# A recurrent FFN in two half-step-shifted waves, the first duo of each transposed ahead of its silu

### What is the reference?

```python
def step(h, _):                          # 30 times
    h = h + 0.01 * jnp.tanh(h)
    h = h * jax.nn.sigmoid(h)            # silu
    h = _layernorm(h, ln_w, ln_b)
    h = jnp.einsum('bsc,dc->bsd', h, W) + b
    return (h, None)
...
x = x + _L0_gnn_ref(_layernorm(x, axis=-1), L0_gnn_adj, adj, L0_gnn_weight, L0_gnn_bias)
x = x + _L0_ffn_ref(_layernorm(x, axis=-1), L0_ffn_ln_w, L0_ffn_ln_b, L0_ffn_W, L0_ffn_b)   # the scan of step
```

### What was edited?

The loop is turned from stages over four duos into 31 rounds, in which wave 0 (duos 0, 1) does step r and wave 1 (duos 2, 3) finishes step r - 1 and begins step r. In each wave the first duo (0 and 2) is transposed first: TensorE transposes H and tanh(H) into the same PSUM bank, where they add up; silu reads that and writes g_t directly, ready for the product, and TensorE transposes g_t back into PSUM, where VectorE takes the statistics. The second duo (1 and 3) has its sum H + T made by GpSimd and keeps the transpose and the copy. VectorE makes no sums; the roots of the two waves are no longer interleaved. The results that go through ScalarE and GpSimd are now graphs 2 and 6.

```diff
--- before.py
+++ after.py
@@ -93,11 +93,11 @@
 WARM_BEFORE_STEPS = 10
 
 
-BY_ACT = (3, 5)
-PRODUCTS = (0, 3, 5, 1, 2, 4, 7, 6)
-
-SUM_BY_DVE = (1, 2)
-SUM_BY_PE = (0, 3)
+BY_ACT = (2, 6)
+
+
+TURNED_FIRST = (0, 2)
+SUM_BY_POOL = (1, 3)
 
 N_WEIGHT_DMAS = 2
 H_BANKS = 4
@@ -179,13 +179,12 @@
         y_ps = [duo_bank(b) for b in Y_BANK]
         gt_ps = [duo_bank(j) for j in range(DUOS)]
         mm_ps = [duo_bank(DUOS + j) for j in range(DUOS)]
-        u_ps = gt_ps
         beside_ps = [ps[:, j, DUO * P:(DUO + 1) * P] for j in range(DUOS)]
 
         def result_ps(g):
 
             j, e = divmod(g, DUO)
-            return beside_ps[j] if e == 1 else mm_ps[j][:, 0]
+            return beside_ps[j] if g in BY_ACT else mm_ps[j][:, e]
 
         wt_ps = ps[:, 2, 0:P]
         bt_ps = ps[:, 3, 0:P]
@@ -295,11 +294,16 @@
             for j in range(PER_WAVE, DUOS):
                 with_bias(j)
 
-            pool.wait_ge(b_raw_ready, 1)
-            for j in range(DUOS):
+            def with_last_bias(j):
+                if j == 0:
+                    pool.wait_ge(b_raw_ready, 1)
                 pool.wait_ge(x1_ready[j], 1)
                 nc.gpsimd.tensor_tensor(x1b[:, j], x1[:, j], b_raw[:].unsqueeze(1).to_broadcast([P, DUO, P]),
                                         ALU.add).then_inc(x1b_ready[j], 1)
+
+            def add_tanh(i, j):
+                pool.wait_ge(tanh_ready[j], i + 1)
+                nc.gpsimd.tensor_tensor(U[:, j], H[:, j], T[:, j], ALU.add).then_inc(sum_ready[j], 1)
 
             def add_bias(i, g):
                 j, e = divmod(g, DUO)
@@ -308,10 +312,18 @@
                 nc.gpsimd.tensor_tensor((o_sb if final else H)[:, j, e], V[:, j, e],
                                         x1b[:, j, e] if final else b_row[:], ALU.add).then_inc(biased[g], 1)
 
+            add_tanh(0, 1)
             pool.wait_ge(b_row_ready, 1)
-            for i in range(STEPS):
-                for g in BY_ACT:
-                    add_bias(i, g)
+            for r in range(STEPS + 1):
+                if 0 < r < STEPS:
+                    add_tanh(r, 1)
+                if r > 0:
+                    add_bias(r - 1, 6)
+                if r < STEPS:
+                    add_tanh(r, 3)
+                    add_bias(r, 2)
+                if 0 < r <= DUOS:
+                    with_last_bias(r - 1)
 
 
         @block.scalar
@@ -361,10 +373,14 @@
                         act.wait_ge(biased[g], i)
                 nc.scalar.activation(T[:, j], H[:, j], ACT.Tanh, scale=1.0 / HSCALE).then_inc(tanh_ready[j], 1)
 
+            def silu_turned(i, j):
+
+                act.wait_ge(sum_ready[j], i + 1)
+                nc.scalar.activation(g_t[:, j], gt_ps[j], ACT.Silu, scale=1.0 / HSCALE).then_inc(silu_ready[j], 1)
+
             def silu(i, j):
                 act.wait_ge(sum_ready[j], i + 1)
-                source = u_ps[j] if j in SUM_BY_PE else U[:, j]
-                nc.scalar.activation(G[:, j], source, ACT.Silu, scale=1.0 / HSCALE).then_inc(silu_ready[j], 1)
+                nc.scalar.activation(G[:, j], U[:, j], ACT.Silu, scale=1.0 / HSCALE).then_inc(silu_ready[j], 1)
 
             def copy_gt(i, j):
                 act.wait_ge(turned[j], i + 1)
@@ -378,12 +394,24 @@
                 act.wait_ge(root_op[w], root_ops(FIRST_STEP + i))
                 nc.scalar.activation(V[:, j, e], result_ps(g), ACT.Copy, scale=root_of(g)).then_inc(scaled[g], 1)
 
-            for i in range(STEPS):
-                for stage in (tanh, silu, copy_gt):
-                    for j in range(DUOS):
-                        stage(i, j)
-                for g in BY_ACT:
-                    scaled_result(i, g)
+            for r in range(STEPS + 1):
+                if r < STEPS:
+                    tanh(r, 0)
+                if r > 0:
+                    copy_gt(r - 1, 3)
+                if r < STEPS:
+                    tanh(r, 1)
+                    silu_turned(r, 0)
+                if r > 0:
+                    scaled_result(r - 1, 6)
+                if r < STEPS:
+                    silu(r, 1)
+                    tanh(r, 2)
+                    tanh(r, 3)
+                    copy_gt(r, 1)
+                    silu_turned(r, 2)
+                    scaled_result(r, 2)
+                    silu(r, 3)
 
 
         @block.vector
@@ -535,19 +563,22 @@
             first_h(3)
 
 
-            def add_tanh(i, j):
-                dve.wait_ge(tanh_ready[j], i + 1)
-                tt(U[:, j], H[:, j], T[:, j], ALU.add).then_inc(sum_ready[j], 1)
-
             def g_stats(i, j):
-                dve.wait_ge(silu_ready[j], i + 1)
-                statistics(j, G)
+                if j in TURNED_FIRST:
+                    dve.wait_ge(turned[j], i + 1)
+                    nc.vector.bn_stats(st[:, j], gt_ps[j].rearrange("p g c -> p c g")).then_inc(
+                        stats_ready[j // PER_WAVE], 1)
+                else:
+                    dve.wait_ge(silu_ready[j], i + 1)
+                    statistics(j, G)
 
             def result(i, g):
 
                 j, e = divmod(g, DUO)
                 final = i == STEPS - 1
                 dve.wait_ge(product_ready[g], i + 1)
+                if j in TURNED_FIRST:
+                    dve.wait_ge(product_ready[g ^ 1], i + 1)
                 wait_root(FIRST_STEP + i, j // PER_WAVE)
                 if i == 0:
                     dve.wait_ge(b_row_ready, 1)
@@ -558,25 +589,23 @@
                 if g in LAST_OF_DUO:
                     done.then_inc((o_ready if final else h_ready)[j], 1)
 
-            LAST_OF_DUO = (1, 2, 4, 6)
-
-            for i in range(STEPS):
-                n = FIRST_STEP + i
-                for j in SUM_BY_DVE:
-                    add_tanh(i, j)
-                g_stats(i, 0)
-                g_stats(i, 1)
-                g_stats(i, 2)
-                root_step(n, 0, 0)
-                g_stats(i, 3)
-
-                for k in range(ROOT_OPS - 1):
-                    root_step(n, 0, k + 1)
-                    root_step(n, 1, k)
-                result(i, 0)
-                root_step(n, 1, ROOT_OPS - 1)
-                for g in (1, 2, 4, 7, 6):
-                    result(i, g)
+            LAST_OF_DUO = (1, 3, 4, 7)
+
+            for r in range(STEPS + 1):
+                if r > 0:
+                    root_steps(FIRST_STEP + r - 1, 1, 0, ROOT_OPS - 1)
+                    result(r - 1, 5)
+                    result(r - 1, 4)
+                    result(r - 1, 7)
+                if r < STEPS:
+                    g_stats(r, 0)
+                    g_stats(r, 1)
+                    root_steps(FIRST_STEP + r, 0, 0, ROOT_OPS - 1)
+                    result(r, 0)
+                    result(r, 1)
+                    g_stats(r, 2)
+                    g_stats(r, 3)
+                    result(r, 3)
 
 
         @block.tensor
@@ -640,35 +669,57 @@
             pe.wait_ge(w_eff_ready, 1)
             pe.wait_ge(b_raw_ready, 1)
 
-            def h_plus_tanh(i, j):
+            def turn_h(i, j):
 
                 pe.wait_ge(h_ready[j], i + 1)
-                if i > 0:
-                    pe.wait_ge(gt_ready[j], i)
-                nc.tensor.matmul(u_ps[j], ident[:], H[:, j], start=True, stop=False)
                 if i == 0 and j == 0:
                     warm_up(WARM_BEFORE_STEPS)
+                for e in range(DUO):
+                    nc.tensor.matmul(gt_ps[j][:, e], H[:, j, e], ident[:], is_transpose=True, start=(e == 0),
+                                     stop=False, skip_group_check=True)
+
+            def turn_tanh(i, j):
+
                 pe.wait_ge(tanh_ready[j], i + 1)
-                nc.tensor.matmul(u_ps[j], ident[:], T[:, j], start=False, stop=True).then_inc(sum_ready[j], 1)
+                for e in range(DUO):
+                    last = nc.tensor.matmul(gt_ps[j][:, e], T[:, j, e], ident[:], is_transpose=True, start=False,
+                                            stop=True, skip_group_check=True)
+                last.then_inc(sum_ready[j], 1)
 
             def turn(i, j):
+
                 pe.wait_ge(silu_ready[j], i + 1)
+                source = g_t if j in TURNED_FIRST else G
                 for e in range(DUO):
-                    last = nc.tensor.transpose(gt_ps[j][:, e], G[:, j, e], ident[:])
+                    last = nc.tensor.transpose(gt_ps[j][:, e], source[:, j, e], ident[:])
                 last.then_inc(turned[j], 1)
 
             def product(i, g):
                 j, e = divmod(g, DUO)
-                pe.wait_ge(gt_ready[j], i + 1)
+                pe.wait_ge(silu_ready[j] if j in TURNED_FIRST else gt_ready[j], i + 1)
                 nc.tensor.matmul(result_ps(g), g_t[:, j, e], w_eff[:], start=True, stop=True).then_inc(product_ready[g], 1)
 
-            for i in range(STEPS):
-                for j in SUM_BY_PE:
-                    h_plus_tanh(i, j)
-                for j in range(DUOS):
-                    turn(i, j)
-                for g in PRODUCTS:
```

(22 more changed lines are left out.)

### What did one profiled run look like?

The page is one execution under the profiler, slowest core; times in us unless marked ns, Lnnn a source line. Parts: engine busy times, 40 slices in busy tenths (PEclk is TensorE's granted clock), DMA queues, the critical chain, the costliest instruction groups (busy, mean ns, idle before and its releaser), DMA issues.

```text
span 169.3 us, 3736 instructions; the slowest of 8 cores (166.5 to 169.3 us)
## 1 busy us (share of the span) xinstructions
PE 161.3 (95%) x1084; PEld 139.9 (83%) x1084; DVE 153.8 (91%) x601; ACT 140.2 (83%) x441; POOL 37.2 (22%) x101
## 2 busy tenths in 40 slices
PE   7469999999999999999999999999999999999992
PEld 7329897878888988888888888888888888988882
DVE  1399879999999999999999999999999999999993
ACT  4066518989999999999999999999999999999991
POOL 4074060122222221112222222111222222221112
PEclk9999999999999999999999999999999999999999
DMA  5910000000000000000000000000000000000003
GB/s 100 252 36 0 6 0 0 2 2 4 0 2 0 4 0 0 2 6 0 0 0 4 2 2 0 0 4 0 0 2 4 2 0 0 0 6 0 0 0 124
DMA packets 1603, 2.38 MB, mean 14 GB/s; under 512 B 176, under 2 KB 816, under 8 KB 1584
## 3 DMA queue, kind: packets, MB, share of 16 engines
q1 hardware_dynamic: 1152, 1.64, 3.8%
q10 hardware_dynamic: 432, 0.52, 1.1%
HBM read 1.64 MB, written 0.52 MB: 13 GB/s over the span
## 4 chain that ended last, share of the span: by engine, by line
DVE 46%; ACT 29%; issue 11%; PE 8%; DMA 3%; ACTq 0%; DVEq 0%; SPq 0%
DVE st L397 26%; ACT T L362 19%; DVE root L426 9%; ACT V L379 5%; ACT G L367 5%; PE ps L604 4%; DVE factors L415 4%; DMA x_in<-in_x 3%; PE ps L592 3%; DVE factors L422 3%; DVE H L556 2%; DVE H L505 1%; DVE part L452 1%; DVE o_sb L556 1%; ACTq L378 0%
## 5 line engine op out<-in xcount | busy, mean ns | idle before, releaser
L663 PE MATMUL ps<-w_eff,g_t 128*128 128x128 f32 x480 | 64.4, 287 | 0.0
L663 PEld LDWEIGHTS ps<-w_eff,g_t 128*128 128x128 f32 x480 | 59.0, 190 | 1.9
L556 DVE SCALAR_TENSOR_TENSOR H<-ps,root,b_row 128x128 f32<-128x128 f32 x174 | 50.3, 345 | 0.8
L308 POOL TENSOR_TENSOR H<-V,b_row 128x128 f32<-128x128 f32 x58 | 26.4, 455 | 111.1 <-ACT V L379 111.0
L397 DVE BATCH_NORM_STATS2 st<-G 128x6 f32<-128x256 f32 x120 | 45.3, 423 | 4.2 <-ACT G L367 0.3
L362 ACT ACTIVATE T<-H 128x256 f32<-128x256 f32 x120 | 43.2, 408 | 4.1 <-DVE H L505 3.5
L652 PE MATMUL ps<-T,ident 128*128 128x256 f32 x120 | 37.6, 395 | 0.0
L648 PE MATMUL ps<-H,ident 128*128 128x256 f32 x120 | 35.9, 381 | 0.1
L371 ACT COPY g_t<-ps 128x256 f32<-128x256 f32 x120 | 35.9, 396 | 0.0
L657 PE MATMUL ps<-ident,G 128*128 128x128 f32 x240 | 32.3, 277 | 0.0
L657 PEld LDWEIGHTS ps<-ident,G 128*128 128x128 f32 x240 | 27.6, 140 | 4.7
(11 more groups left out here) (46 smaller groups left out, 65.2 us busy)
## 6 DMA issues: line engine op xcount, KB each, us to landing
out<-o_sb SPq DMA_DIRECT2D x2, 256.0 KB, 2.2
adj_in<-in_adj ACTq DMA_DIRECT2D x2, 128.0 KB, 4.4
x_in<-in_x SPq DMA_DIRECT2D x2, 128.0 KB, 4.2
x_in<-in_x SPq DMA_DIRECT2D x1, 256.0 KB, 6.7
adj_in<-in_adj ACTq DMA_DIRECT2D x1, 256.0 KB, 6.8
gw_sb<-in_L_gnn_weight SPq DMA_DIRECT2D x1, 256.0 KB, 6.8
rows<-in_vectors SPq DMA_DIRECT2D x1, 256.0 KB, 6.9
fw_sb<-in_L_ffn_W SPq DMA_DIRECT2D x1, 64.0 KB, 6.8
```

Source lines behind the costliest of these rows:

```text
L308: nc.gpsimd.tensor_tensor((o_sb if final else H)[:, j, e], V[:, j, e], x1b[:, j, e] if final else b_row[:], ALU.add).then_inc(biased[g], 1)
L556: done = stt(out=(o_sb if final else H)[:, j, e], in0=result_ps(g), scalar=root_of(g), in1=x1b[:, j, e] if final else b_row[:], op0=ALU.mu ...
L663: nc.tensor.matmul(result_ps(g), g_t[:, j, e], w_eff[:], start=True, stop=True).then_inc(product_ready[g], 1)
```

### What were the times without the change?

| | value |
|---|---|
| measured time, median of 3 | 172.81 us (172.53 to 173.08) |
| profiled execution: time, span | 171.13 us, 169.3 us |
| TensorE busy | 161.3 us (95%) |
| VectorE busy | 153.8 us (91%) |
| ScalarE busy | 140.2 us (83%) |
| GpSimd busy | 37.2 us (22%) |
| chain that ended last | VectorE 46%, ScalarE 29%, issue 11%, TensorE 8% |
| ScalarE copies of G transposed (L371) | 120 of 396 ns |

### What was expected?

VectorE was taken to bound the loop, with one wave's chain about as long. Thirty steps at 4.74 instead of 4.69 us add 1.5 us, the second wave's later end about 1 us: 175.0 us, range 168 to 181.

### Did it help?

Run time went up by 8.8%.

The changed kernel takes 187.72 us (187.06 to 188.22), the kernel before 172.67 us beside it: a ratio of 1.0884, with a 95% interval of 1.0824 to 1.0944. The forecast was slower, by about 2 us; it is 15 us.

A forecast was written before the change was run, and what follows sets the result against it.

The forecast's parts named there:

- the treatment of GpSimd: GpSimd's add of 256 columns in the loop: estimated at 0.8 us, counted only as a link between tanh and silu.
- the chain of one wave: Dependent operations of wave 0 in one step, from root through results, tanh, GpSimd's add, silu to statistics: 4.6 to 4.8 us.
- the sum of VectorE's work: VectorE's operations in one loop step: 4.69 - 0.75 + 0.6 + 0.2 = 4.74 us.
- badly placed waits: Waits falling badly in the engines' fixed orders: a step could reach 4.9 us, and the time 180 us.
- VectorE as the bound: In the loop VectorE sets the step of 4.69 us, waiting only about 0.13 us of it.
- ScalarE and TensorE became lighter: In the loop two of four copies leave ScalarE, and one-pass transposes replace TensorE's two-pass 256-column sums; no time given.
- The adds and the wait behind them: VectorE's two adds in each step, removed by the change: 0.75 us saved per step.
- Roots in series: The two waves' roots on VectorE no longer interleave: about 0.72 us each, 1.44 for two, 0.6 us per step back.
- Statistics read from PSUM: Two of VectorE's statistics per step now read PSUM: perhaps 0.1 us more.
- the tail ahead of the root: On VectorE the end of the statistics ahead of the first root shows: 0.1 us per step.
- The second wave's later end: At the kernel's end the second wave finishes about 1 us later than before, its offset paid once.

### Why the prediction missed by 13 us

**The cause.** The forecast was 175.0 us; the changed kernel took 187.72 us. GpSimd's new sum of duo 3 (128x256, 0.72 us) is under way when VectorE comes to the second operation of wave 0's root, a tensor_scalar (one tensor with constants) of 128x40, and that operation doesn't finish until the sum has. It takes 0.62 us instead of 0.19, and VectorE is the engine whose order sets the step, so all of it is paid, 30 times: 13 us. With that sum taken off GpSimd (the silu of duo 3 then reads H without its tanh) the kernel took 174.73 us instead of 187.72, and the step fell from 5.16 to 4.73 us. With the sum left in and only begun after the root, it took 183.78 us. And the kernel before, given a GpSimd add of the same size laid over the first root operation, took 187.78 us, but 172.26 us with the same add 0.9 us earlier in the step, beside VectorE's statistics.

The Trainium skill has this rule, in "SBUF — State Buffer", section "Who interferes with whom": VectorE and GpSimd share one pair of SBUF ports, a tensor_scalar that uses both of VectorE's ports takes part, and whichever comes second blocks fully. The traces agree with the order of events: the blocked operation ends 0.05 us after the sum in the changed kernel and 0.03 us after the add in the kernel before. That ports are the resource shared is the skill's statement, and no run here shows that these tensor_scalars used both; the runs show who blocks whom and for how long.

**The step that failed** is the treatment of GpSimd. The prediction put its add only into the chain of one wave, at an estimated 0.8 us (0.725 measured), and asked whether it stays hidden. As a link of that chain it did: VectorE waited for no sum. What it did to an engine that doesn't wait for it was put at nothing, without a reason: the sum of VectorE's work took each root's operations at the lengths they have alone. That term measured 0.43 us in each step, 13 us in all, and the range up to 181 us, drawn for badly placed waits, didn't hold it.

**VectorE as the bound** was right. In the changed kernel its order still sets the step, and from 60 to 150 us no wait of VectorE for another engine stands among the waits of the profile. ScalarE and TensorE became lighter, as forecast: ScalarE was busy 140.2 us before and 134.2 after, TensorE 161.3 and 155.8. The chain of one wave was said to have little slack, and it had little: with duo 3's sum taken off, duo 1's silu ended 0.18 us before VectorE began the statistics of that duo (95.17, 95.35).

**The sum of VectorE's work**, apart from the overlap, came out right as a whole, but partly by luck, as misses of its terms cancelled. It said 4.74 us per step, and with duo 3's sum taken off GpSimd the step is 4.73 us and the time 174.73 us, against the 175.0 forecast. The adds and the wait behind them gave 0.89 us (0.75 was counted). Roots in series cost 0.85 us each, 1.70 against 0.88 interleaved, so 0.8 us back where 0.6 was counted: from the start of the scan, the root's last operation, to the first result it takes about 0.42 us, not the scan's 0.29. Statistics read from PSUM cost nothing extra (422 ns against 419 from SBUF) where 0.1 us was allowed; the tail ahead of the root is the 0.1 us that was expected.

**The second wave's later end** was put at 1 us, and the traces bear it out. From the first statistics of the last step to the end of the span it takes 6.46 us in the kernel before (162.84 to 169.3) and 7.91 us in the changed kernel (177.39 to 185.3); 0.43 of the 1.45 us between them is the long root operation once more. With duo 3's sum taken off it takes 7.41 us (166.29 to 173.7), 0.95 more than before.

**What the trace of before could have told.** Ahead of the loop GpSimd already makes adds of 128x256 and 128x128 beside the same root operations. The timeline of the kernel before, there:

```profile
9.95 2.19 POOL L285 TENSOR_TENSOR xg<-x_in,rows 128x256 f32<-128x256 f32 x2 [0.80 <-DMA fw_sb<-in_L_ffn_W]
...
11.58 0.60 DVE L415 TENSOR_SCALAR factors<-st 128x16 f32<-128x16 f32 x1
...
12.10 0.58 POOL L293 TENSOR_TENSOR fw_w<-fw_sb,rows 128x128 f32<-128x128 f32 x1
12.29 0.43 DVE L422 TENSOR_SCALAR factors<-factors 128x40 int32<-128x40 int32 x1
```

Both root operations are far longer than in the loop (0.16 and 0.17 us), and both end 0.04 us after the GpSimd operation that was under way (12.18 after 12.14, 12.72 after 12.68). This is a reading of the trace; no run varied it. The prediction read these operations only from inside the loop, where GpSimd's bias adds ran beside the results.

### What carries over to other kernels?

Before work is moved to an idle GpSimd, lay its operations on the timeline of VectorE and look which VectorE operations they will meet: beside statistics and results with a PSUM input a 0.7 us add cost nothing here, over one 0.16 us tensor_scalar it cost 0.5 us in each step. If an operation of fixed size shows two lengths in one trace, compare its end with the ends on the other engine; that reading was available before the change. And where an overlap of this kind sits on the bounding engine, even a wait that pushes the other engine's operation out of the way can pay: 183.78 against 187.72 us.

### What was not expected of the hardware?

- A tensor_scalar of 16 or 40 elements per partition was held up by GpSimd for as long as GpSimd's operation still ran (0.62 and 0.69 us), while statistics, and results with one input in PSUM, kept their lengths beside the same adds.
- The other direction was not seen in the loop. With duo 3's sum taken off, duo 1's sum began 0.1 us before the end of a scan that reads two SBUF tiles (93.99, the scan until 94.09) and took 0.73 us, no longer than beside nothing but statistics. Ahead of the loop of the kernel before, a 128x256 add of GpSimd took 1.51 us (the median of the four there is 0.75) beside tensor_tensors and other operations of VectorE, and a scan that began while a GpSimd add was under way took 0.54 us instead of 0.29. What lengthened these two was not tried.
- Statistics of 256 columns cost the same from PSUM as from SBUF: 0.34 us from start to start in the changed kernel (96.99, 97.33, 97.66).
